# Products of a cleared bf16 tile, never read, on TensorE at launch and in the first and last phases

**Trace summary.** The page is one execution under the profiler, slowest core; times in us unless marked ns, Lnnn a source line. Parts: engine busy times, 40 slices in busy tenths (PEclk is TensorE's granted clock), DMA queues, the critical chain, the costliest instruction groups (busy, mean ns, idle before and its releaser), DMA issues.

```text
span 347.3 us, 16653 instructions; the slowest of 8 cores (341.5 to 347.3 us)
## 1 busy us (share of the span) xinstructions
PE 300.9 (87%) x7104; PEld 223.4 (64%) x7104; DVE 254.5 (73%) x693; ACT 227.4 (65%) x531; POOL 187.3 (54%) x363
## 2 busy tenths in 40 slices
PE   2699999898899898999998888999999999899865
PEld 1366656565677676666666656767776766676654
DVE  3457878856879989956788887878878899875420
ACT  2335545778898895455554448999996644798921
POOL 2658465525747664222344357888876554756340
PEclk9999999999999999999999999999999999999975
DMA  7531010320000000000000000000000000000000
GB/s 124 169 83 36 30 37 17 102 83 5 2 4 3 3 4 2 4 4 5 3 4 4 5 4 3 4 2 2 6 2 5 4 5 4 9 12 9 17 10 15
DMA packets 4824, 7.30 MB, mean 21 GB/s; under 512 B 1040, under 2 KB 3856, under 8 KB 4752
## 3 DMA queue, kind: packets, MB, share of 16 engines
q1 hardware_dynamic: 3888, 6.03, 6.4%
q10 hardware_dynamic: 864, 0.21, 0.3%
HBM read 5.72 MB, written 0.52 MB: 18 GB/s over the span
## 4 chain that ended last, share of the span: by engine, by line
PE 65%; DVE 13%; ACT 12%; issue 5%; DMA 1%; POOL 1%; DVEq 1%; SPq 0%; ACTq 0%; POOLq 0%
PE ps_scores_t L859 14%; PE ps_back L800 8%; PE ps_hidden L766 8%; PE ps_back L780 7%; PE ps_scores L730 6%; ACT probs L655 4%; PE ps_wide L822 4%; PE ps_hidden L872 4%; DVE shifted L1091 3%; PE ps_wide L820 3%; DVE row_max L1086 3%; PE ps_back L745 2%; PE ps_hidden L840 2%; PE ps_scores L716 2%; PE ps_hidden L849 2%
## 5 line engine op out<-in xcount | busy, mean ns | idle before, releaser
L655 ACT ACTIVATE probs<-ps_scores_t 128x512 f32<-128x512 f32 x112 | 66.9, 597 | 57.8 <-PE ps_scores_t L859 57.3
L1086 DVE TENSOR_REDUCE row_max<-ps_scores 128x8 f32<-128x512 f32 x112 | 71.5, 679 | 20.9 <-PE ps_scores L730 20.5
L1091 DVE TENSOR_TENSOR shifted<-ps_scores,row_max 128x512 f32<-128x512 f32 x112 | 76.6, 698 | 0.0
L859 PE MATMUL ps_scores_t<-ident,shifted 128*128 128x128 f32 x448 | 72.1, 284 | 3.9 <-DVE shifted L1091 3.1
L859 PEld LDWEIGHTS ps_scores_t<-ident,shifted 128*128 128x128 f32 x448 | 49.4, 142 | 9.3 <-DVE shifted L1091 4.1
L505 POOL TENSOR_TENSOR k_slots<-k_self,slot_mask 128x512 f32<-128x512 f32 x24 | 24.9, 1040 | 39.0 <-ACT k_self L613 32.9
L730 PE MATMUL ps_scores<-k_slots,q_rows 32*32 32x256 f32 x1792 | 42.2, 395 | 0.0
L766 PE MATMUL ps_hidden<-turned,w_mlp 128*128 128x128 f32 x192 | 29.4, 299 | 11.5 <-ACT turned L591 8.9
L766 PEld LDWEIGHTS ps_hidden<-turned,w_mlp 128*128 128x128 f32 x192 | 24.9, 203 | 16.0 <-ACT turned L591 10.5
L505 POOL TENSOR_TENSOR k_slots<-k_ctx,slot_mask 128x512 f32<-128x512 f32 x32 | 33.3, 1040 | 0.0
L465 POOL TENSOR_TENSOR x_bias<-x,rows 128x128 f32<-128x128 f32 x64 | 28.6, 455 | 5.5 <-DVE x L1119 5.5
(11 more groups left out here) (99 smaller groups left out, 560.1 us busy)
## 6 DMA issues: line engine op xcount, KB each, us to landing
w_mlp<-in_w_mlp SPq DMA_DIRECT2D x3, 512.0 KB, 3.4
rows<-in_rows SPq DMA_DIRECT2D x1, 960.0 KB, 5.7
w_qo<-in_w_qo SPq DMA_DIRECT2D x7, 128.0 KB, 2.1
ctx_t<-in_ctx SPq DMA_DIRECT2D x1, 512.0 KB, 9.4
w_ctx<-in_w_ctx SPq DMA_DIRECT2D x1, 512.0 KB, 10.2
out<-x SPq DMA_DIRECT2D x8, 64.0 KB, 1.6
w_self<-in_w_self SPq DMA_DIRECT2D x3, 128.0 KB, 2.8
x<-in_x SPq DMA_DIRECT2D x1, 384.0 KB, 6.2
```

The costliest lines, as they stand in the source:

```text
L655: nc.scalar.activation(probs[:, 4 * u:4 * u + 4, :], ps_scores_t[:, :] .rearrange("p (h t) -> p h t", t=P), ACT.Exp, scale=SCALE).then_inc ...
L859: ins = nc.tensor.transpose(ps_scores_t[:, q * P:(q + 1) * P], shifted[:, n % 2, u, q * P:(q + 1) * P], ident[:, :])
L1086: v.tensor_reduce(row_max[:, HALF_HEADS * u:HALF_HEADS * (u + 1)].rearrange("p (g s) -> p g s", s=SLOTS), half(ps_scores, u), AX_X, ALU.ma ...
L1091: v.tensor_tensor(shifted[:, n % 2, u, :].rearrange("p (g s k) -> p g s k", s=SLOTS, k=LEN), half(ps_scores, u), row_max[:, HALF_HEADS * u ...
```

**Old kernel.**

| | us |
|---|---|
| median of 3 runs | 349.87 (349.01 to 350.55) |
| profiled execution | 349.13 |
| its span on the slowest core (core 5) | 347.3 |
| spans of the eight cores | 341.5 to 347.3 |
| TensorE busy on core 5 | 300.9 (87%) |
| first instruction of VectorE on core 5 | 1.03 |
| first matmul on core 5 | 5.37 |
| matmuls on core 5's chain of waits between 6.66 and 26.24 us, summed | 15.3 |
| granted clock of core 5, 331 to 334 us / from 334 us to the end | 0.91 / 0.50 |
| granted clock of core 4 in the same stretches | 1.00 / 1.00 |

**Task.**

```python
def block(x, context):          # L0, L2, L3; L1 has the cross attention alone, with RMS norm and rope
    x = x + attention(norm(x), norm(x)) @ Wo + bo       # 16 heads, softmax over 64 keys
    x = x + attention(norm(x), context) @ Wo2 + bo2
    x = x + gelu(norm(x) @ W1 + b1) @ W2 + b2
    return x                    # L2 normalises behind each sum instead of ahead of it
```

**Modification.** A bf16 tile of 128 x 128 is cleared by VectorE's first instruction. TensorE multiplies it by itself, one matmul of 128 columns each, into PSUM that is free at the time: 34 times before anything else, 8 or 12 at a time at places of the first phases, and 12, 8 and 10 at a time in each phase from 56 on. In phase 56 TensorE also waits first until the last scores have been read, as the products of the tail go into their bank. Nothing reads the products. The other branch (phases with no MLP_UP) gets the same calls in the same places.

```diff
+        blank = sb("blank", [P, P], BF16)
...
             def _(pe):
+                def keep_busy(count, out_tile):
+
+                    for _ in range(count):
+                        nc.tensor.matmul(out_tile, blank[:, :], blank[:, :], start=True, stop=True)
+
+                pe.wait_ge(blank_cleared, 1)
+                keep_busy(34, ps_hidden[:, 0:P])
                 pe.wait_ge(ident_loaded, 16)
...
                 for j in PHASES:
+                    if j == UNITS:
+                        pe.wait_ge(shifted_ready.sem, shifted_ready.at(UNITS - 1))
                     if has_mlp(j + MLP_UP):
                         if exists(j):
                             scores(j)
+                        if 0 <= j < 2:
+                            keep_busy(8, ps_hidden[:, 0:P])
                         if exists(j + OUT):
                             turn_attention(j + OUT)
                         if has_mlp(j + MLP_OUT):
                             mlp_down(j + MLP_OUT)
+                        if j >= UNITS:
+                            keep_busy(12, ps_scores[:, 3, 0:P])
                         if exists(j - 1):
                             transposes(j - 1, 1)
                         if turns_of(j):
                             turns(j)
+                        if j >= UNITS:
+                            keep_busy(8, ps_scores[:, 3, 0:P])
+                        if j < 2:
+                            keep_busy(8, ps_hidden[:, 0:P])
                         if exists(j + OUT):
                             project(j + OUT)
+                        if j >= UNITS:
+                            keep_busy(10, ps_scores[:, 3, 0:P])
                         mlp_up(j + MLP_UP)
...
                             qkv(j + QKV)
+                        if j < 1:
+                            keep_busy(12, ps_hidden[:, 0:P])
...
                     if j == PHASES[0]:
+                        v.memset(blank[:, :], 0.0).then_inc(blank_cleared, 1)
                         own_sides()
```

More of the change, by code:

```diff
@@ L260, in build @@
         setup_mem = sem("setup_mem")
+        blank_cleared = sem("blank_cleared")
         sides_cleared = sem("sides_cleared")
```

**Outcome.** Run time stayed within half a per cent, down by 0.45%.

| | before | after |
|---|---|---|
| median us (8 runs each) | 349.86 | 348.30 |
| ratio of undisturbed runs | | 0.9955 (95%: 0.9933 to 0.9977) |
| profiled execution, us | 349.13 | 347.35 |
| spans of the cores, us | 341.5 to 347.3 | 343.8 to 345.6 |

The kernel is faster by 0.45%, 1.6 us. The medians and the highest times hold runs in which a whole die ran at a lower clock (354.7 and 358.1 us); the ratio leaves them out.

What follows compares the result with a forecast made beforehand. TensorE was taken to bound both ends. Launch gains 3.0 us on core 5, its tail draws (344.3 us); core 4 gains 1.5, loses 3.7 (343.7). About 3 us off 349.9 gives 346.9 us, range 343.5 to 350.8.

Steps and rivals of the forecast that it cites:

- The outcome given the most chance: Whole kernel: faster by over 0.5%, chance 0.60, against 0.22 for within 0.5% and 0.18 for slower by over 0.5%.
- An early rise is worth 6.4 us, less 3.4 us for the products: Launch, core 5: slow matmuls between 6.66 and 26.24 us shrink from 15.3 to 8.9 us; net gain 3.0 us.
- the core said to gain 1.5 us: Core 4 at launch: sped up near 20 us already, so an early rise is worth about 4.9 us, net 1.5.
- The three blocks of the launch named as lying on the path: Products behind the qkv groups of phases -1 and 0 and behind the second scores: 32 x 0.06 = 1.9 us.
- A product costs 0.06 us fast and 0.14 slow: Each added matmul on TensorE: cost estimated by half of an fp32 transpose, at the high and low clock.
- The tail products cost 1.2 us in each of three phases, 3.7 us in all: Tail: 30 products per phase are 1.8 us, some 1.2 us exposed; a 3.7 us loss on never-slowed cores.
- Kept high, the clock gives 3.7 us back and the products cost 3.7, so the tail is a draw on a core that had slowed: Tail, core 5: three slow MLP groups and part of a fourth come back, about 3.7 us, against 3.7 of products.
- The strongest way to the other side: A product costs 0.28 us slow, 0.11 fast: launch 6 us late, tail loses 3 more, about 354 us.

**Why the prediction was right in its direction and its range, and half wrong in its size.**

The main cause of the outcome: the products at launch put TensorE at its high clock for the first units. The point to compare is the start of TensorE's transpose of the attention in phase 56, called the turn of phase 56 here; all launch effects lie before it, the tail behind it. It came 2.0 us earlier in the mean over the cores, and on the latest core at 323.0 us where it had been 326.7. The products of the tail gave part of that back. They stand between dependent matmuls and add 3.3 to 3.5 us on a core whose clock held; and no core ended more than half a microsecond sooner from that turn than one whose clock had fallen for good (22.0 us). The core that ended last shows both: before the change it (core 5) turned at 325.4 us and needed 22.0 more, after it (core 1) 322.5 and 23.1. That is 2.9 us gained at launch, 1.1 lost in the tail, 1.8 in all.

With the launch products alone the kernel took 346.78 us (0.9936 of the time before, 95%: 0.9913 to 0.9960), with the tail products alone 351.91 us (1.0068, 1.0043 to 1.0092), with both 348.30 us (0.9955, 0.9933 to 0.9977). The tail products alone cost time, clear of noise; beside the launch products their cost is read from the cores' tails, as the intervals of the first and the last figure overlap. The two effects do not add up either: they would give 1.0004.

The forecast was 346.9 us, 3 us less than before; measured were 348.3 us and 1.6 us less. The outcome given the most chance, faster by over 0.5%, was missed narrowly, at 0.45%.

- **An early rise is worth 6.4 us, less 3.4 us for the products: right.** That was for the core that had ended last, where the turn of phase 56 came 3.2 us earlier (325.39 to 322.22 us); the core said to gain 1.5 us gained 1.0. The three blocks of the launch named as lying on the path, 32 products, took 0.67 + 0.67 + 0.55 = 1.9 us on the chain, as forecast. The first turn came 1.3 us later on that core and 1.0 in the mean, for a forecast of 1.5. Not foreseen was that some lead gets lost on the way. In the mean over the cores it is 2.8 us at the scores of unit 3 (30.9 to 28.1 us) and still at those of unit 27, then 2.5 at unit 33, 2.1 at unit 41 and 2.0 at unit 49 and at the turn of phase 56. Why it shrinks there stays open.
- **A product costs 0.06 us fast and 0.14 slow: right at the high clock, too much at the low.** 12 products took 0.67 us (56 ns each) and, at the low clock, 1.28 us (107 ns). The Trainium skill, TensorE: Matmul & The Clock Gate, section "Wait — 56ns, not 53.3ns?", gives 55.6 and 106.7 ns for back-to-back matmuls of 128 columns at the two levels; the trace agrees.
- **The tail products cost 1.2 us in each of three phases, 3.7 us in all: right.** Between the same matmuls of phases 56 to 59 a core whose clock held needed 7.34, 5.59 and 5.13 us against 6.18, 4.41 and 4.01, together 3.5 us more. Against the kernel with the launch products alone it is 3.3 us: there such a core ran from the turn of phase 56 to the end in 18.2 us, with the whole change in 21.5. The products of phase 59 stand behind the last real matmul and cost nothing: the kernel ended 2.3 to 2.4 us after that matmul with and without them.
- **Kept high, the clock gives 3.7 us back and the products cost 3.7, so the tail is a draw on a core that had slowed: this step failed.** It took for granted that the clock would be kept. (It also had the fall on core 5 at 333.7 us; the granted clock reads 0.50 from 333.5 on.) No product stands in the one long wait of the tail, 1.86 us for VectorE's result behind the last product of probabilities and values, and the clock still fell at its end or within 2 us of it, on two cores of eight in the profiled execution (core 1 read 0.50 from 330 to 333 us, core 5 from 331.5 to 334). The kernel's work and the products brought it back some 3 us later, but these cores needed 23.1 and 23.2 us from the turn of phase 56 to the end, against 22.0 before the change on the core that ended last and 21.6 where it held. The slowest core after the change was one of them, at 345.6 us where the forecast had 344.3; core 5, for which that figure was made, ended at 345.4, with 3.2 us gained before that turn and 1.2 lost behind it.
- **What would have kept it:** the waits, not the chain. With 24 products in that wait none of the eight cores fell before phase 58 (345.15 us); with 18 more in each wait for gelu none fell before its last real matmul, each core needed 18.2 or 18.3 us, and the kernel took 343.21 us, 0.9836 of the time before (0.9787 to 0.9885).
- **The strongest way to the other side** wanted a product as dear as a whole fp32 transpose (0.28 us slow, 0.11 fast) and a launch 6 us late. The products cost 0.107 and 0.056 us, and the launch started 1.0 us late in the mean.

At launch too it is the products between the units that count. With the first 34 products alone the clock rose on five of eight cores (on the other three the first q, k and v took 0.8 us, as before the change) and was back at 0.50 by 9 us, behind waits of TensorE for ScalarE and VectorE in the first units (1.09 us at 8.4 us on core 4); the kernel took 350.05 us, ratio 1.0033. Without those 34 but with the other launch products it took 348.24 us, ratio 0.9967.

**What to carry to other kernels.**

Here products that kept TensorE's clock up were worth what the real work behind them gained at the high clock, and cost nearly their own length where they stood between dependent matmuls (30 of 56 ns are 1.7 us, of which 1.1 to 1.2 us showed in each phase). So put them into waits that the trace shows, sized a little under the wait (24 in one of 1.86 us, 18 in one of 1.23 us), and leave none of the long waits open: here that turned a gain of 0.45% into one of 1.64%. With many cores judge by the slowest one: a clock that falls on some cores only is paid for in nearly every execution (five of six with the launch products alone), and a cost put on all of them hits also those that had nothing to win.

**What the runs showed of the hardware that was not expected.**

- After waits of 1.2 to 1.9 us in otherwise busy phases the clock fell to its lower level (1.2 of 2.4 GHz), at the end of the wait or up to 2 us behind it, with TensorE at work again. Before the change the long wait of core 5 ended at 331.57 us and the clock read 1.00 until 333 and 0.50 from 333.5 on. It did not fall each time: in that execution cores 3 and 4 kept it to their last real matmul, in the same program with the same waits. That the waits cause the falls is shown by filling them: with the long wait filled none fell before phase 58, with all three filled none fell before its last real matmul. The Trainium skill, TensorE: Matmul & The Clock Gate, section "What's actually happening", says that the monitor's window does not start with the kernel, so that the point of a transition varies. The trace agrees that the point varies at launch, and does not show the window itself: before the change the rise came ahead of the scores of unit 1 on core 2 (0.72 us), between those of units 1 and 2 on cores 3, 5 and 7 (1.16, then 0.71 us) and within those of unit 2 on cores 0 and 1 (0.92 and 1.06 us).
- The granted clock in the profile reads 1.00 ahead of a core's first transition, though matmuls there take twice their time: before the change 1.00 all through the first 20 us, with four transposes in 1.11 us. In the run with the first 34 products alone the same stretch reads 0.50 on a core whose clock had risen and fallen. At launch the durations tell the level, the column does not.
- With the tail products alone the clock was low for a while on 32 of 40 cores of five executions, with both parts on 16 of 48 of six. The tail's program is the same; why the falls are rarer with the launch products stays open, as does how much of the outcome it carries.
